# Scan slots on TensorE: the gate projection of the next head moved ahead of the diagonal products and the states

## The edit

In slots 1 to 31 the gate projection of h0 is issued ahead of the diagonal products and the states of h1, with the same wait for `gs_done`; in slot 0 it stays where it was. Nothing else is touched: the same matmuls, banks and semaphore counts, and the order on the other engines is as before.

```diff
+        GATE_FIRST = range(1, H)
...
                     out_product(t, k, bank[6])
                     if t == 0:
                         square_sums(k)
+                def gate_product():
+
+                    n = h0[0]
+                    if n:
+                        pe.wait_ge(q["gs_done"], n)
+                    split_product(bank[1][:, :], lambda a, kt: w[a][:, (KT + kt) * P:(KT + kt + 1) * P],
+                                  lambda a, kt: hTs[:, a, kt, :]).then_inc(q["pg"], 1)
+
+                if h0 and s in GATE_FIRST:
+                    gate_product()
                 if h1:
                     n = h1[0]
                     pe.wait_ge(q["xdt_done"], n + 1)
...
                     last.then_inc(q["ps"], 1)
-                if h0:
-                    n, hid = h0
-                    if n:
-                        pe.wait_ge(q["gs_done"], n)
-                    split_product(bank[1][:, :], lambda a, kt: w[a][:, (KT + kt) * P:(KT + kt + 1) * P],
-                                  lambda a, kt: hTs[:, a, kt, :]).then_inc(q["pg"], 1)
+                if h0 and s not in GATE_FIRST:
+                    gate_product()
                 group_slot(s)
```

## The computation

```python
proj = x @ in_proj_w.T
gate, hbc, dt = jnp.split(proj, [I, I + CD], axis=-1)
hbc = silu(conv(hbc, conv_w) + conv_b)               # 4 taps along the tokens
hs, B, C = jnp.split(hbc, [I, I + G * N], axis=-1)
...
Y_diag = jnp.einsum('bclhn,bcshn,bhcls,bcshd->bclhd', Cc, Bc, Lmat, Xc)
states = jnp.einsum('bclhn,bhcl,bclhd->bchdn', Bc, decay_states, Xc)
...                                                  # states carried from chunk to chunk
Y_off = jnp.einsum('bclhn,bchdn,bhcl->bclhd', Cc, states_prev, state_decay)
y = (Y_diag + Y_off).reshape(b, s, H, P) + D_res
h32 = y * jax.nn.silu(gate.astype(jnp.float32))
...                                                  # grouped RMS norm
return norm_w * h32 @ out_proj_w.T
```

## Where the time went without the edit

| | us |
|---|---|
| median of three runs | 447.63 |
| the profiled execution's own time | 447.94 |
| its span on the slowest core | 446.1 |
| TensorE matmuls busy | 395.2 (89%) |
| VectorE busy | 373.3 (84%) |
| ScalarE busy | 282.5 (63%) |
| GpSimd busy | 282.9 (63%) |
| projections of the heads (L492, out of wA), first to last start | 63.2 to 305.6 |

### Profiler output for the unedited kernel

One profiled execution on the slowest core, in us unless ns is written; L12 is line 12 of the kernel. 1 busy time (PEld: TensorE's weight loads), 2 busy tenths in 40 slices (PEclk: granted clock), 3 DMA queues, 4 the chain that ended last, 5 costly groups with the idle time before them and its releaser, 6 DMA issues.

```text
span 446.1 us, 8481 instructions; the slowest of 8 cores (438.5 to 446.1 us)
## 1 busy us (share of the span) xinstructions
PE 395.2 (89%) x2883; PEld 278.9 (63%) x2883; DVE 373.3 (84%) x768; ACT 282.5 (63%) x657; POOL 282.9 (63%) x298
## 2 busy tenths in 40 slices
PE   6768788899999989989889899998889999978687
PEld 2345656568678567766666576867636656637556
DVE  2598987899999979968887998979877987698676
ACT  1278888989889887955668568876014232575522
POOL 1516456987887876975567777987798644810800
PEclk9699999999999998998999898999989999988789
DMA  7901051131241171241126732220065000010000
GB/s 173 309 32 53 26 133 55 49 135 56 57 134 47 49 235 50 65 122 52 48 96 179 281 95 73 71 71 1 2 209 216 1 0 2 0 45 12 2 1 12
DMA packets 20426, 36.26 MB, mean 81 GB/s; under 512 B 3872, under 2 KB 9760, under 8 KB 19744
## 3 DMA queue, kind: packets, MB, share of 16 engines
q1 hardware_dynamic: 20384, 35.73, 26.2%
HBM read 35.33 MB, written 0.39 MB: 80 GB/s over the span
## 4 chain that ended last, share of the span: by engine, by line
PE 43%; DVE 23%; ACT 12%; issue 8%; DMA 8%; POOL 3%; SPq 1%; ACTq 0%; POOLq 0%; DVEq 0%
PE bank L492 16%; DMA wB<-in_wob 7%; ACT rel L1287 4%; PE bank L580 3%; PE bank L809 3%; DVE OH L2096 3%; ACT xbuf L1275 3%; PE bank L654 3%; DVE ug L1680 2%; PE bank L663 2%; PE bank L625 2%; DVE u L1774 2%; DMA x_sb<-in_x 2%; PE bank L615 2%; DVE wk L2076 1%
## 5 line engine op out<-in xcount | busy, mean ns | idle before, releaser
L492 PE MATMUL bank<-hTs,wA 128*128 128x512 bf16 x384 | 94.8, 390 | 1.8 <-DVE u L1774 1.8
L1774 DVE SCALAR_TENSOR_TENSOR u<-bank,chn,u 128x511 f32<-128x511 f32 (+2 forms) x96 | 71.4, 744 | 1.4
L492 PEld LDWEIGHTS bank<-hTs,wA 128*128 128x128 bf16 x384 | 38.6, 101 | 40.0 <-issue 6.1
L2286 POOL TENSOR_TENSOR yb<-yv,gs 128x512 f32<-128x512 f32 x31 | 39.6, 1277 | 28.0 <-DVE yv L1800 27.2
L580 PE MATMUL bank<-wB,yb 128*128 128x256 bf16 x384 | 49.8, 279 | 0.0
L2304 POOL TENSOR_TENSOR yb<-yb 128x512 bf16<-128x512 f32 x31 | 32.6, 1050 | 26.2 <-ACT ysq L1312 20.9
L654 PE MATMUL bank<-Mm,xbuf 128*128 128x128 f32 x256 | 35.3, 281 | 8.4 <-DVE yv L1800 4.3
L580 PEld LDWEIGHTS bank<-wB,yb 128*128 128x128 bf16 x384 | 37.7, 98 | 6.4
L1287 ACT ACTIVATE rel<-csb,cs 128x128 f32<-128x128 f32 x128 | 41.4, 417 | 0.0
L2292 POOL TENSOR_TENSOR xbuf<-CT,Em 128x384 f32<-128x384 f32 x32 | 34.0, 1063 | 7.3 <-ACT Em L1284 7.2
L654 PEld LDWEIGHTS bank<-Mm,xbuf 128*128 128x128 f32 x256 | 31.6, 194 | 10.2 <-ACT xbuf L1263 5.0
(11 more groups left out here) (305 smaller groups left out, 952.7 us busy)
## 6 DMA issues: line engine op xcount, KB each, us to landing
wA<-in_win SPq DMA_DIRECT2D x32, 256.0 KB, 3.9
csb<-csd SPq DMA_DIRECT2D x32, 256.0 KB, 3.6
wB<-in_wob SPq DMA_DIRECT2D x8, 512.0 KB, 5.7
w<-in_w SPq DMA_DIRECT2D x2, 1664.0 KB, 12.3
w<-in_w SPq DMA_DIRECT2D x1, 2048.0 KB, 12.2
wbr<-in_wbc SPq DMA_DIRECT2D x1, 1024.0 KB, 11.2
yb<-in_wmod SPq DMA_DIRECT2D x4, 256.0 KB, 9.8
wbr<-in_wmod SPq DMA_DIRECT2D x1, 1024.0 KB, 6.9
```

Of the source, the lines that this page charges most:

```text
L492: last = nc.tensor.matmul(out, wpart(a, kt), hpart(c, kt), start=n == 0, stop=n == 5)
L1774: nc.vector.scalar_tensor_tensor(out=u[:, n % 2, d:S], in0=bank[0][:, 0:S - d], scalar=chn[:, hid, 3 - d:4 - d], in1=u[:, n % 2, d:S], op0 ...
L2286: nc.gpsimd.tensor_tensor(yb[:, n % 8, :], yv[:, n % 2, :], gs[:, n % 4, :], ALU.mult)\
```

## Expected

It took the late scan to be bound by a loop between nearly full TensorE and VectorE; about 6 us lost in the paying slots against 1.5 us won by filled pauses gave +4.5 us: 452.1 us, range 446.5 to 457.5.

## Timing with the edit

Slower: a run takes 0.71% more time than it did.

| | before | after |
|---|---|---|
| median of 20 runs each, us | 446.9 | 450.39 |
| lowest run, us | 445.09 | 447.36 |
| the profiled execution's own time, us | 447.94 | 448.2 |
| its span on the slowest core, us | 446.1 | 446.4 |
| mean of the eight cores' spans in it, us | 443.6 | 443.7 |

The ratio is 1.0071, 95% interval [1.0044, 1.0098]: slower by 0.7%, about 3.2 us. Some runs of every kernel were slower, some of them with a lower clock on one die (481.46 us in one, at 0.80 to 0.81 on four cores); medians here are over all runs, ratios and intervals over the others alone, so a ratio can differ a little from the quotient of the medians.

What follows compares the result with a forecast made beforehand.

Steps and rivals of the forecast that it cites:

- The moved product takes about 1.3 us and delays the states by that: TensorE, late plain slots: six of twelve matmuls that take 2.75 us move ahead of the states, which come 1.3 us later.
- xT and the next transposes come about 1.1 us later in a plain slot: VectorE, late plain slots: it takes the first state about 0.1 us after the states end, so xT slips about 1.1 us.
- The early slots have slack: Early slots: states end near 120.6 and are taken at 122.38, behind group-projection taps, slack for the 1.3 us.
- A weight wait swallows the delay of the slot before: Every fourth late slot: ScalarE waits 3.24 us for output weights, which swallows a delay of the slot before.
- Eight slots pay: Late slots 16, 19, 20, 23, 24, 27, 28, 31: three lose near 1.1 us, the others near 0.6, about 6 us.
- 1.5 us are won by filling pauses: TensorE's pause ahead of the diagonal products: filling it ends the next input projection sooner; ScalarE's wait 13.5 us, 1.5 won.

## Afterwards

### Why the prediction was right, and what it had wrong

The change made the kernel slower by 0.71% [0.44%, 0.98%], about 3.2 us on 446.9; forecast was 452.1 us, a loss of 4.5 us, with a range of 446.5 to 457.5, and measured was 450.39. The direction and its reason held; that the sum came near is in part luck, since terms that were too large on both sides cancelled.

The main cause is the order in the late slots, 16 to 31: with the gate product in front only there the kernel took 452.04 us, ratio 1.010 [1.007, 1.013]; with it in front only in slots 1 to 15 it took 448.44 us, ratio 1.002 [0.999, 1.005]. In the late slots TensorE and VectorE form a loop, from the transposes over the states product to the first carried state, xT (the inputs of the next head, made by VectorE) and the next transposes. The product that nobody needs before the next slot was put inside that loop. VectorE's wait for the states grew from 4 times and 5.0 us to 19 times and 17.7 us, and the late plain slots 28 and 29 grew from 6.74 to 7.24 us on every core.

Point by point:

- *The moved product takes about 1.3 us and delays the states by that.* Right: it is 1.46 us in the timeline, of which the last tenths overlap with what follows.
- *xT and the next transposes come about 1.1 us later in a plain slot.* This term was mis-sized, and it is the step that failed: the slot grew by 0.50 us. The loop alone now takes 5.54 us from the transposes (from 286.75 us in the profile) to the end of the states at 292.29, and 1.71 us from there over VectorE to the next transposes at 294.00, 7.25 us in all. Taking 1.46 us out leaves 5.8 us; the old slot took 6.74 us, so VectorE's own work, not this loop, set its length, and the loop had about 0.95 us of slack. The estimate compared two instants in one slot, the end of the states and the start of the first carried state, only 0.1 us apart. That gap was not the slack of the loop: TensorE was still catching up in that stretch, 6.62 us a slot against VectorE's 6.75, so the gap was 0.11 us in one slot and 0.18 us in the next.
- *The early slots have slack.* Right for slots 1 to 13, which became 0.35 us shorter together (0.45 us where only the early slots were reordered). Not for slot 15, below.
- *A weight wait swallows the delay of the slot before.* Right for that one slot. The issue of the output weights' transfer did not move with the newest xT: in slots 26 and 30 the issue came 0.44 and 0.91 us before the preceding xT with the old late order, and 0.95 and 1.42 us before it with the new one, on every core of six kernels, so that about 0.5 us comes back at such a wait. The four late slots with a weight wait gave 1.73 us back against the 2.02 us that the eight plain late slots lost (means over the cores of the two profiled executions). That is not assured: with only the late slots reordered the four took 0.74 us more than before, as the transfers took longer. The wait of 3.24 us that stood for all of them was the longest of four, which sum to 10.8 us.
- *Eight slots pay, 16, 19, 20, 23, 24, 27, 28 and 31, three at 1.1 us and five at 0.6, about 6 us.* The list was largely wrong: those eight slots together grew by 1.9 us (means over the cores). Slots 28 and 29 paid 0.50 us each, 17 paid 0.45, 16 paid 0.35 and 25 paid 0.2; slots 23, 27 and 31, which took 7.13 us or more before, paid 0.1 us or nothing; slot 24 became 0.1 and slot 20 1.0 us shorter. Slot 19 paid most: 1.12 us on its quickest cores and 2.1 us in the mean.
- *1.5 us are won by filling pauses.* Too much: ScalarE's wait for the input projection fell from 13.5 to 8.4 us, and no more than 0.35 us of it came back, in the first 13 slots.
- *Not foreseen: TensorE's low clock.* In slot 15, behind a wait for weights, the core that was looked at ran its transposes at half clock (0.50 in the profile's window) and took 9.0 instead of 7.6 us. The clock fell in slot 15 with the old order too, but there it cost less: with the old order it fell on 11 of 40 cores (five kernels) and the slot then took 7.8 to 8.5 us; with the early slots reordered it fell on 16 of 24 cores (three kernels) and the slot took 8.8 to 10.3 us. That the smaller slack of the loop makes the same low stretch dearer fits this, and is argued, not shown. In slot 19 an input projection ran at half clock (2.68 instead of 1.46 us); the slot took 10.9 us or more instead of 9.5 us on 13 of 24 cores with the new order there (three kernels, VectorE's order as it was), and never over 9.8 us on 32 cores with the old one (four kernels). Against that, slot 20 took over 10.6 us on 12 of 24 cores with the old order (three kernels; six of eight in the kernel before) and on 5 of 24 with the new (one of eight in the kernel after). The mean granted clock of the cores was 0.958 before and 0.964 after, so the low stretches did not grow in all; what changed is where they fell and what they cost there.

That the wait for the states is the mechanism of the plain slots is read from the timeline: after the change VectorE idles 0.77 us for the states and TensorE 0.41 us for xT in both plain slots that were read, and the steps between fill the 7.25 us. The other reading, that TensorE itself has no room for the product at the new place, does not fit its 0.41 us of idle time. A run meant to part the two, with VectorE's order changed so that xT no longer stands behind the states, gave 7.71 us for the plain slots 25, 28 and 29 with and without the change; as that is longer than 7.25 us, it would have hidden the delay in either case, and it decides nothing. That order costs 2.2% by itself: xT then waits 1.11 us for ScalarE's tanh in the plain slots that were read, so it is no remedy either.

What stays open: the profiled executions account for 1.7 us between the first and the last xT, the 20 runs for 3.2 us. The time is that of the slowest of eight cores, whose spans differ by 5 us and more within a run, and one profile of each kernel does not say which slots make the slowest core slower. And the late loss did not split cleanly: with the product in front in slots 18 to 20 alone the ratio was 1.0000 [0.9963, 1.0038], in the other late slots alone 1.0007 [0.9969, 1.0044], both on another chip than the 1.010 of all late slots. The second of these has every delay of the plain slots in its trace, 2.35 us, less 1.2 us given back at the weight waits. So the half microsecond a plain slot is shown on every core, but how much of the 3.2 us it makes, beside slots 15 and 19 and the weight transfers, is not.

### What to carry to other kernels

Before moving work into a pause of one engine, ask whose loop the new place lies in: an operation that is needed only in the next slot belongs behind the ones that other engines wait for, even where a pause stands open in front of them. The slack of such a loop is the slot's length less the sum of the loop's own steps, and not the gap seen at one hand-over, which was 0.1 us here where the slack was about 0.95 us. A slot that waits for a transfer whose issue does not hang on the delayed step gives back what the one slot before it lost, here about 0.5 us and not the sum of the slots before, and only where the transfer itself takes no longer.

### What the runs showed of the hardware

TensorE's clock after a pause was not a matter of the pause's length alone. The profile's windows for the kernel after, core 0 (window us, length, busy us of each engine with counts, granted clock, DMA share, GB/s): the pause for weights and xT ends at 165.7, and around 198.6 to 203 lies slot 19. Below a stretch's windows stands its timeline, with TensorE's idle time in brackets.

```profile
158.00:165.70 7.70, 5.05 (x33) 3.40 (x33) 4.58 (x11) 5.38 (x12) 4.31 (x6) 0.99 0.97 283
165.70:168.00 2.30, 2.21 (x11) 2.15 (x12) 1.88 (x5) 1.05 (x5) 0.88 (x1) 0.50 0.05 18
...
165.79 1.12 PE L616 MATMUL bank<-cst,xT 128*128 128x128 f32 x4 [2.67 <-DVE xT L1846]
...
198.60:200.00 1.40, 1.39 (x6) 0.95 (x7) 1.40 (x4) 0.45 (x1) 1.40 (x2) 0.88 0.72 263
200.00:203.00 3.00, 3.00 (x11) 1.71 (x10) 0.37 (x1) 0.65 (x1) 0.41 (x1) 0.50 0.00 1
...
198.61 1.13 PE L434 MATMUL bank<-wbr,ug 128*128 128x256 f32 x4 [2.61 <-ACT gm L1344]
199.58 2.68 PE L493 MATMUL bank<-hTs,wA 128*128 128x512 bf16 x6
```

The kernel before, core 7, the same slot 15:

```profile
158.00:166.20 8.20, 5.24 (x35) 3.44 (x34) 4.55 (x10) 5.51 (x12) 4.38 (x6) 1.00 0.99 269
166.20:168.50 2.30, 2.15 (x19) 2.01 (x20) 2.30 (x6) 1.46 (x6) 0.93 (x1) 1.00 0.12 45
...
166.34 0.66 PE L615 MATMUL bank<-cst,xT 128*128 128x128 f32 x4 [3.11 <-DVE xT L1839]
```

The kernel before, core 0, the same slot 15, which took 8.06 us:

```profile
168.70:172.00 3.30, 3.30 (x18) 2.62 (x17) 2.96 (x6) 3.08 (x12) 1.04 (x2) 0.50 0.00 0
...
168.18 0.71 PE L615 MATMUL bank<-cst,xT 128*128 128x128 f32 x4 [2.63 <-DVE xT L1839]
```

The kernel after, core 4, slot 19:

```profile
198.00:201.00 3.00, 3.00 (x25) 2.32 (x23) 1.78 (x3) 1.76 (x4) 0.50 (x1) 1.00 0.05 19
...
196.71 1.13 PE L434 MATMUL bank<-wbr,ug 128*128 128x256 f32 x4 [2.61 <-ACT gm L1344]
197.67 1.46 PE L493 MATMUL bank<-hTs,wA 128*128 128x512 bf16 x6
```

On core 0 after the change TensorE had idled 2.67 us and then ran at 0.50, the lower of its two levels (1.2 GHz); on core 7 before, it had idled 3.11 us and ran at 1.00 (2.4 GHz), and on core 0 before it had idled 2.63 us and fell to 0.50. In slot 19 cores 0 and 4 had both idled 2.61 us; behind the four matmuls of the modulation rows (1.13 us on both) one ran the six of its projection at half clock (2.68 us), the other at full clock (1.46 us). The Trainium skill, "TensorE: Matmul & The Clock Gate", section "What's actually happening", says that the array's clock is gated by a monitor of recent activity whose observation runs freely and is not started by the kernel; by that rule, equal pauses may end at either level, as on cores 0 and 4. What the traces add is that the order of work changes how often a low stretch falls on a slot and what it costs there: slot 15 had one on 16 of 24 cores with the new order and took 8.8 to 10.3 us, and on 11 of 40 with the old order, where it took 7.8 to 8.5 us.

At full clock the moved projection is 1.46 us for six matmuls of 512 columns; less the 0.38 us of one matmul's own record that is 0.216 us from one to the next. The Trainium skill, "TensorE: Matmul & The Clock Gate", section "Back-to-back issue gap", gives two figures for 512 columns: columns divided by 2.4 GHz plus 2.5 ns, 215.8 ns, for a single pair, and about 131 ns in a stream of weight loads and matmuls. The moved projection is such a stream, and the trace agrees with the first and not with the second.
